# Up-projections of a mixture of experts as three one-pass float32r products of exact halves, with smaller rings and a new order of parts

**Trace summary.** One profiled execution on the slowest core, in us unless ns is written; L12 is line 12 of the kernel. 1 busy time (PEld: TensorE's weight loads), 2 busy tenths in 40 slices (PEclk: granted clock), 3 DMA queues, 4 the chain that ended last, 5 costly groups with the idle time before them and its releaser, 6 DMA issues.

```text
span 593.6 us, 10888 instructions
## 1 busy us (share of the span) xinstructions
PE 521.2 (88%) x3891; PEld 326.8 (55%) x3904; DVE 376.4 (63%) x816; ACT 362.5 (61%) x707; POOL 280.4 (47%) x535
## 2 busy tenths in 40 slices
PE   5587989899998998999999899999998999997664
PEld 2243455566564666675756465664646575674532
DVE  3465746566777676578658667677587267727554
ACT  5036454457674849567675747685576566755643
POOL 3959724455356345562635345462433452454230
PEclk9989979999999999999999899999999999999699
DMA  6968521222232221414140501331130221005000
GB/s 176 191 187 238 127 71 45 77 55 68 59 102 65 63 51 33 119 29 112 33 112 12 133 12 31 103 87 45 52 71 15 64 62 46 11 24 147 11 9 20
DMA packets 66446, 43.99 MB, mean 74 GB/s; under 512 B 36616, under 2 KB 61064, under 8 KB 66392
## 3 DMA queue, kind: packets, MB, share of 16 engines
q1 hardware_dynamic: 60064, 37.56, 24.5%
q10 hardware_dynamic: 6328, 5.73, 3.6%
HBM read 30.49 MB, written 12.39 MB: 72 GB/s over the span
## 4 chain that ended last, share of the span: by engine, by line
PE 59%; ACT 19%; DVE 14%; POOL 3%; issue 2%; DMA 2%; ACTq 0%; POOLq 0%; SPq 0%; DVEq 0%
PE big L650 19%; PE small L683 9%; ACT PA L878 6%; PE small L629 4%; DVE neg_maxA L1202 3%; PE small L748 2%; PE big L602 2%; PE small L796 2%; PE small L587 2%; PE big L719 2%; PE small L766 2%; PE big L413 2%; PE big L724 2%; DVE qscale L1189 1%; ACT z L954 1%
## 5 line engine op out<-in xcount | busy, mean ns | idle before, releaser
L1202 DVE TENSOR_REDUCE neg_maxA<-big 128x8 f32<-128x1024 f32 x64 | 76.7, 1216 | 23.6 <-PE big L602 23.1
L902 ACT ACTIVATE tB<-big,route_half 128x128 f32<-128x128 f32 x128 | 36.6, 370 | 73.3 <-PE big L650 73.3
L1106 POOL TENSOR_TENSOR vB<-vB,route_c 128x512 f32<-128x512 f32 x32 | 33.6, 1052 | 86.2 <-DVE vB L1261 85.8
L878 ACT ACTIVATE PA<-big 128x1024 f32<-128x1024 f32 x64 | 63.7, 1034 | 13.2 <-PE big L617 12.7
L650 PE MATMUL big<-w1T,xTB 128*128 128x512 f32 x128 | 64.5, 628 | 3.7 <-DVE vB L1254 3.7
L683 PE MATMUL small<-w2T,hTB 128*128 128x256 f32 x288 | 65.6, 382 | 1.0 <-ACT hTB L915 0.7
L650 PE MATMUL big<-w3T,xTB 128*128 128x512 f32 x128 | 60.3, 593 | 0.0
L683 PEld LDWEIGHTS small<-w2T,hTB 128*128 128x128 f32 x288 | 53.7, 190 | 9.4 <-issue 1.8
L1114 POOL TENSOR_SCALAR_AFFINE_SELECT PC<-PC 128x1024 f32<-128x1024 f32 x32 | 35.1, 1102 | 28.2 <-ACT PC L878 28.2
L1202 DVE TENSOR_REDUCE neg_maxC<-big 128x8 f32<-128x1024 f32 x32 | 38.4, 1213 | 15.0 <-PE big L724 14.9
L1222 DVE SCALAR_TENSOR_TENSOR tB<-tB,big 128x512 f32<-128x512 f32 (+1 forms) x48 | 26.2, 546 | 26.1 <-ACT tB L902 25.9
(11 more groups left out here) (194 smaller groups left out, 1197.8 us busy)
## 6 DMA issues: line engine op xcount, KB each, us to landing
parts_qA<-QP SPq DMA_DIRECT2D x16, 192.0 KB, 2.4
QA<-parts_qA SPq DMA_DIRECT2D x32, 96.0 KB
parts_kC<-KPC SPq DMA_DIRECT2D x16, 192.0 KB, 2.1
KC<-parts_kC SPq DMA_DIRECT2D x16, 192.0 KB, 2.9
parts_qC<-QPC SPq DMA_DIRECT2D x16, 192.0 KB, 2.1
QC<-parts_qC SPq DMA_DIRECT2D x16, 192.0 KB, 2.9
x<-in_x SPq DMA_DIRECT2D x16, 128.0 KB, 2.6
QA<-parts_qA SPq DMA_DIRECT2D x32, 64.0 KB
```

What stands on the lines that cost most here:

```text
L878: return op(dst[:, 8 * j:8 * (j + 1), :], ps[:].rearrange("p (h t) -> p h t", t=P), ACT.Exp, scale=scale).then_inc(S[name], 1)
L902: ins = op(tB[:, (e0 + i) * HID:(e0 + i + 1) * HID], ps[:, i * HID:(i + 1) * HID], ACT.Tanh, scale=rt["half"][:, e0 + i:e0 + i + 1])
L1106: g.tensor_tensor(hB[:, sl].rearrange("p (e h) -> p e h", e=4), vB[:, sl].rearrange("p (e h) -> p e h", e=4), rt["c"][:, e0:e0 + 4].unsque ...
L1202: v.tensor_reduce(dst[:, 8 * j:8 * (j + 1)], ps[:].rearrange("p (h t) -> p h t", t=P), FREE, ALU.max, negate=True).then_inc(S[name], 1)
```

**Old kernel.**

- median of three executions: 596.72 us (594.95 to 598.55)
- span of the profiled execution: 593.6 us
- busy share of TensorE, its weight loads: 88%, 55%
- busy share of VectorE, ScalarE, GpSimd: 63%, 61%, 47%
- mean granted TensorE clock: 0.975 of full
- HBM: 30.49 MB read, 12.39 MB written, 72 GB/s over the span

**Task.**

```python
x = x + xattn0(layernorm(x), ctx, ctx)     # A: 32 query heads of 8, 8 key heads, softmax
x = x + ffn0(layernorm(x), ...)            # B: mixture of 8 experts, top 2, and a shared one
x = x + xattn1(layernorm(x), ctx, Wq, Wkv, Wout)   # C: 16 heads of 16, causal
x = x + ffn1(layernorm(x), w1, w2)         # D: 256 -> 1024 -> 256, quantised, gelu

# ffn0, the part that the change touches
scores = sigmoid(xf @ gate_w.T);  top 2 of scores + bias
h = silu(rin @ w1[e].T) * (rin @ w3[e].T)          # rin = xf * score, for each chosen expert e
routed += h @ w2[e].T
shared = silu(xf @ sw1.T) * (xf @ sw3.T) @ sw2.T
```

**Change tried.** The two operands of the up-projections are split into a high half (the number rounded to float32r by ScalarE's copy) and a low half (the number less its high half, VectorE). A product is then three float32r products: high by high, high by low, low by high. The weights' halves are made once in the head, by new parts H.0 to H.4 (ScalarE) and L.0 to L.4 (VectorE); the rows' halves in B1 of each tile. The weights are loaded to places that are used later by others (w1 and w3 to KC and QC, the gate's to the end of PA). B2 is one product of 264 columns instead of two of 136 and 128.

```diff
-        w_ab = [sb(f"w{n}T", [P, DC, E * HID]) for n in (1, 3)]
-        w_sg = sb("sw1T_gateT", [P, DC, HID + E])
-        w_s3 = sb("sw3T", [P, DC, HID])
+        w_hi = [sb(f"w{n}T_hi", [P, DC, E * HID], F32R) for n in (1, 3)]
+        w_lo = [sb(f"w{n}T_lo", [P, DC, E * HID], F32R) for n in (1, 3)]
+        g_hi = sb("sw1T_gateT_sw3T_hi", [P, DC, GATED], F32R)
+        g_lo = sb("sw1T_gateT_sw3T_lo", [P, DC, GATED], F32R)
...
-            def experts(s, u, wa, wb, na, nb, ready=None):
-                ps, full = s.fill()
-                if ready:
-                    s.wait(*ready)
-                for w, n, o in ((wa, na, 0), (wb, nb, BANK)):
-                    for c in range(DC):
-                        last = mm(ps[:, o:o + n], xTB[u][:, c, :], w[c], start=(c == 0), stop=(c == DC - 1))
-                last.then_inc(full, 1)
+            def product(s, t, u, out, hi, lo, first=False):
+                for c in range(DC):
+                    mm(out, xTB_hi[u][:, c, :], hi[c], start=(c == 0), stop=False)
+                    mm(out, xTB_hi[u][:, c, :], lo[c], start=False, stop=False)
+                if first:
+                    s.wait("xlB", t)
+                for c in range(DC):
+                    last = mm(out, xTB_lo[u][:, c, :], hi[c], start=False, stop=(c == DC - 1))
+                return last
...
+                product(s, t, u, ps[:, 0:GATED], [g_hi[:, c, :] for c in range(DC)], [g_lo[:, c, :] for c in range(DC)], True)\
+                    .then_inc(full, 1)
...
+            def four_experts(s, t, u, cols):
+                ps, full = s.fill()
+                for i in range(2):
+                    last = product(s, t, u, ps[:, i * BANK:(i + 1) * BANK], [w_hi[i][:, c, cols] for c in range(DC)],
+                                   [w_lo[i][:, c, cols] for c in range(DC)])
+                last.then_inc(full, 1)
...
+            def H(s, t, u, j):
+                if j == 0:
+                    act.wait_ge(w_in["gate"], 16 * 3)
+                    op(g_hi[:], g_raw, ACT.Copy).then_inc(S["w_hi"], 1)
+                else:
+                    if j == 1:
+                        act.wait_ge(w_in["up"], 16 * 2)
+                    i, c = divmod(j - 1, DC)
+                    op(w_hi[i][:, c, :], w_raw[i][:, c, :], ACT.Copy).then_inc(S["w_hi"], 1)
...
+            def LO(s, t, u, j):
+                dve.wait_ge(S["w_hi"], j + 1)
+                if j == 0:
+                    v.tensor_tensor(g_lo[:], g_raw, g_hi[:].bitcast(F32), ALU.subtract).then_inc(S["w_lo"], 1)
+                else:
+                    i, c = divmod(j - 1, DC)
+                    v.tensor_tensor(w_lo[i][:, c, :], w_raw[i][:, c, :], w_hi[i][:, c, :].bitcast(F32), ALU.subtract)\
+                        .then_inc(S["w_lo"], 1)
...
+            def B1(s, t, u):
+                ps = s.seen()
+                s.wait("xTB", t)
+                v.tensor_tensor(xTB_lo[u][:].rearrange("p c t -> p (c t)"), ps[:, 0:D],
+                                xTB_hi[u][:].bitcast(F32).rearrange("p c t -> p (c t)"), ALU.subtract).then_inc(S["xlB"], 1)
```

```diff
+            if i >= KA_RING:
+                eng.wait_ge(S["PA"], 4 * KCHUNK * (i - KA_RING + 1))
...
             def X_(s, t, u):
-                sp.dma_start(X[:, t, :], a["x"][t]).then_inc(x_in[t], 16)
+                if t >= X_RING:
+                    s.landed("stored", t - X_RING)
+                sp.dma_start(X[:, t % X_RING, :], a["x"][t]).then_inc(x_in[t], 16)
...
+            def KO(s, t, u):
+                sp.wait_ge(S["w_lo"], 5)
+                for x in KC:
+                    sp.dma_start(x[K1:KM, :, :], onesb[0:KM - K1, :].unsqueeze(1).broadcast_to([KM - K1, H1, P])).then_inc(S["k_ones"], 16)
...
-                transpose(bf(ps)[0:2 * H0, 0:P], nm2A[:].rearrange("p c i h -> p (c i h)"), identb[:]).then_inc(full, 1)
+                transpose(bf(ps)[:, 0:P], nm2A[:], identb[:]).then_inc(full, 1)
...
-        vB = sb("vB", [P, NE * HID])
-        hB = vB
+        vB = hB = tB
...
-                    for x in KC:
-                        after_fills()
-                        filled(g.memset(x[K1:KM, :, :], 1.0))
```

All five orders are new. Their first lines, before and after (SyncE, ScalarE, VectorE), and the fillers:

```diff
-        K/0 A1/0 X/2 A1r/0 V/0 A1/1 X/3 A1r/1 S2/0 V/1 C0/0 A1/2 X/4 K/1 A3/0 Kr/1 C2.1/0 A3/1 C2r.1/0 A1r/2 A1/3
+        C0/0 X/2 X/3 X/4 C0/1 X/5 V/0 X/6 X/7 K/0 A1/0 S2/0 A1r/0 A1/1 A1r/1 A1/2 V/1 A3/0 A1/3 A3/1 A1r/2 K/1 X/8
...
-        W.0/0 A0/0 A1/0 A0/1 S1.0/0 S1.1/0 A1/1 Kr/0 W.1/0 W.2/0 A0/2 A1/2 W.3/0 S2.0/0 S2.1/0 A3/0 A0/3 C2.1/0
+        W.0/0 W.3/0 A0/0 W.2/0 A1/0 A0/1 S1.0/0 S1.1/0 Kr/0 H.0/0 A1/1 W.1/0 A0/2 H.1/0 A0/3 H.2/0 A1/2 H.3/0 A0/4
...
-        A0/0 K/0 A0/1 A0/2 S1.0/0 A2.0/0 SF.0/0 A2.1/0 A0/3 A2.2/0 A2.3/0 A2.0/1 A2.1/1 SF.1/0 A2.2/1 A2.3/1 A0/4
+        A0/0 A0/1 A0/2 K/0 A0/3 A0/4 A0/5 A0/6 A0/7 L.0/0 S1.0/0 A2.0/0 A2.1/0 A2.2/0 A2.3/0 SF.0/0 A2.0/1 A2.1/1
...
-    A1/1:4 S1.0/0:3 A2.0/0:22 A2.2/0:3 A2.3/0:3 A2.0/1:6 A2.2/1:3 A2.3/1:3 S2.0/0:4 A4.0/0:3 A5.0/0:4 A4.0/1:6
-    A6.0/0:3 A2.0/2:3 A2.2/2:3 C9/15:3 D2/14:1 D1/15:2 D3/14:5 D4/14:4
+    A1/0:9 A2.0/0:8 D3/14:5
```

More of the change, by code:

```diff
@@ L19 @@
 BF16 = mybir.dt.bfloat16
+F32R = mybir.dt.float32r
 ALU = mybir.AluOpType
@@ L50 @@
 KCHUNK = 4
+KA_RING = 2
+X_RING = 12
 KROWS = 3 * HD0 + 2
 E, HID = 8, 128
+SG = HID + E
+GATED = SG + HID
 NE = E + 1
@@ L318, in build @@
         oA = two("oA", [P, D])
-        xTB = two("xTB", [P, DC, P])
+        xTB_hi = two("xTB_hi", [P, DC, P], F32R)
+        xTB_lo = two("xTB_lo", [P, DC, P], F32R)
         eB = sb("gate_exp", [P, E])
@@ L427, in seen, with guarded, after @@
                 return rings[which][uses[which][self.tile, self.part][0] % len(rings[which])]
+            def guarded(self, engine):
+                return f"{engine}:{self.part}/{self.tile}" in GUARDS
+            def after(self, part, tile):
+                which = PARTS[part][0]
+                use, size = uses[which][tile, part][0], len(rings[which])
+                self.eng.wait_ge(full[which][use % size], use // size + 1)
             def go_on(self, part):
@@ L730, in C5 @@
                 s.wait("nm2C", t)
-                transpose(bf(ps)[0:2 * H1, 0:P], nm2C[:].rearrange("p i h -> p (i h)"), identb[:]).then_inc(full, 1)
+                transpose(bf(ps)[:, 0:P], nm2C[:], identb[:]).then_inc(full, 1)
             def C6(s, t, u, j):
                 ps, full = s.fill()
+                if t == 0 and j == 0:
+                    pe.wait_ge(S["k_ones"], 32)
                 if j == 0:
@@ L881, in A4 @@
             def A4(s, t, u, j):
+                if s.guarded("scalar"):
+                    s.after("A5.1", t - 1)
+                if t == 0 and j == 3:
+                    act.wait_ge(S["w_lo"], 1)
                 exps(s, j, PA, float(HD0) ** -0.5, "PA")
@@ L889, in B1 @@
                 ps = s.read()
[L890 removed]
+                op(xTB_hi[u][:].rearrange("p c t -> p (c t)"), ps[:, 0:D], ACT.Copy).then_inc(S["xTB"], 1)
             def B2(s, t, u):
@@ L923, in C2 @@
                 ps = s.read()
+                if s.guarded("scalar"):
+                    s.after("C7", t - 2)
                 op((qTC, kTC)[j][u][:].rearrange("p m t -> p (m t)"), ps[:, 0:D], ACT.Copy)
@@ L1089, in C4 @@
                 s.before("mTC", t)
-                two_parts(s, t, nmC[u][:], [nm2C[:, i, :] for i in range(2)], "nm2C")
+                two_parts(s, t, nmC[u][:], [nm2C_parts[:, i, :] for i in range(2)], "nm2C")
             def A6(s, t, u):
                 s.wait("oA", t, 2)
-                g.tensor_tensor(X[:, t, :], X[:, t, :], oA[u][:], ALU.add).then_inc(S["x1_done"], 1)
+                g.tensor_tensor(X[:, t % X_RING, :], X[:, t % X_RING, :], oA[u][:], ALU.add).then_inc(S["x1_done"], 1)
             def B3(s, t, u):
@@ L1166, in stats_of @@
             def stats_of(s, t, stage):
-                chain(s, t, v.bn_stats(stats[stage][t % 2][:], X[:, t, :]))
+                chain(s, t, v.bn_stats(stats[stage][t % 2][:], X[:, t % X_RING, :]))
                 v.bn_aggr(mv[stage][:, t, :], stats[stage][t % 2][:]).then_inc(S[f"mv{stage}"], 1)
```

321 lines of the change are left out of this document (170 added, 151 removed), and 2 rows, old and new, of the table PARTS.

**Predicted.** TensorE was taken to bound the middle stage (94% busy), after a latency-bound head. Profiled 593.6 - 27 - 2.5 + 3 - 4 = 563.1 us, with the median of runs 3.1 above: 566 us, range 552 to 584.

**Outcome.** Faster: a run takes 6.8% less time than it did.

The changed kernel takes **555.98 us** (median of 4 runs, 553.24 to 558.15) beside 596.42 us (594.95 to 598.55) for the kernel before: a ratio of 0.932, 95% interval 0.928 to 0.937. The forecast was 566 us with a range of 552 to 584. The total lies in the range; the shares that were to make it up do not hold, and most of what follows is about that.

What follows compares the result with a forecast made beforehand.

Steps and rivals of the forecast that it cites:

- B3, B4 and B2: Up-projections in the middle: cheaper float32r matmuls save 2.04 us a tile, 32.6 over 16, 83% on the path: -27 us.
- The first rival: Middle: ScalarE and VectorE take over as bound, half of the passes' gain remains; 580 us, or 576 with the head's; chance 0.20.
- Faster passes, late consumers: Middle: vB, which frees the four-expert buffers, comes late; with the low half of x +3 us (0 to +14).
- Weight loads: Up-projections: loads grow from 24 to 30 a tile but stay hidden under the passes, 0.
- A3 and C5: Transposes of the negated maxima, widened to 128 columns: shorter pause before the next matmul, -2.5 us (at best -3.5, worst nothing).
- Low half of x: One more VectorE subtraction of 0.42 us a tile, mostly covered behind four matmuls; its cost was put into the +3.
- The head: KC fills and fillers leave the chain (-3.6 and -2.4), added delay +2 (0 to +5): -4 us, from +3 to -10.
- The sign that I named for being wrong: Head: a first A2 after 26 us without an earlier first B2 would show the forecast wrong.
- Rings: Shared places and later reads of x and keys: waits fall on work long done or with slack, 0.
- The new order in the middle and the tail: Tail: same parts in nearly the same order, less 10 fillers, 0 within 2 us; the middle's order had no term.
- the new order and head give more: Rival: all of 32.6 and 3.5, and 10 in the head, are gained, below 553 us; chance 0.05.

Runs made afterwards that it cites:

- the kernel with loads late: Changed kernel with gate, w1 and w3 loads behind the first keys' read, gate's low half behind tile 0's A2, f2's load behind QA's first read: 555.3 us.

**Why the prediction was right, and where it was not.**

From the profiled 593.6 us to 553.3 are 40.3 us; the forecast had 30.5 of them, by these steps.

- **B3, B4 and B2, -27.** Right in kind: 24 records a tile, one pass each, neither at two cycles a column nor issued as float32. Two sizes were off. I took 0.216 us for 512 columns from the bf16 row and 0.112 for 264; they are 0.227 and 0.122. By these distances the 32.6 us are 27.5 (1.44 us a tile in B3 and B4, 0.28 in B2). Against float32 products of the new shape, where B2 is already one product of 264 columns, TensorE is busy 25.7 us less. And I took 83% of it to be on the path, the share of L650's busy time that lay on the chain before; it is 18.8 / 25.7 = 0.73, and 14.6 / 22.2 = 0.66 in the middle alone. That share is a slope at one point: it is 0.80 for 33 us of work added to the changed kernel and 0.45 for 33 taken away. The first rival (other engines take over) is right in its direction, and what it takes is a quarter to a third, not half.
- **Faster passes, late consumers, +3.** 7.5 us more idle time of TensorE. This and the 83% count the same thing twice in part; taken together, -27 and +3 were -24 and measured -18.8 by the medians.
- **Weight loads, 0.** Right. 188 ns loads lie inside the 0.227 us rhythm (190 ns before). The list of what overlaps in the section "The mechanism" of the Trainium skill's "TensorE: Matmul & The Clock Gate" lets a load overlap only a matmul on other rows; the trace disagrees here too. The same section also lets a load into the background weight buffer go ahead, and that the trace doesn't contradict, so the 18 us of that rule follow from the list alone.
- **A3 and C5, -2.5.** The pause became shorter, as predicted from the rows, but what its removal gives (1.0 us by the medians) can't be told from nothing, nor from the 2.5. I had put it on the path with no row that said it was there.
- **Low half of x, 0.** Right for the order that the change has (no wait of TensorE for it), wrong as a property of the operation: set elsewhere TensorE waits some 20 us for it.
- **The head, -4.** Wrong in sign: the first B2 is 1.9 us later. The KC fills are off the chain, as said. But the delay, "+2 (0 to +5)", was 9.1 us at the first A2: it had the wait for the gate weights in it but no time in which ScalarE stands in issuing loads (the only issue that I priced was one of 0.34 us), and ScalarE stood up to 3.53 us in one. And the fillers that I counted as removed pieces of the chain, a gain of 2.4 us, went with a higher clock: without them the head of the kernel before is 3.8 us longer, not shorter. The sign that I named for being wrong, a first A2 after 26 us without an earlier first B2, is what came.
- **Rings, 0.** In keeping with the runs in the new order, as part of a remainder of 1.0 us, give or take 3.
- **The new order in the middle and the tail, 0.** This step failed. "The tail has the same parts in nearly the same order" was written of the tail, and the middle got no term at all, while its rows held the room: 29.5 us idle in the earlier trace rows and stretches at half clock. The order alone took 13.5 us of that idle time, 6.5 us of busy time (at most 3.4 of them by the clock) and 2.9 us of tail: with its losses in the head 19 us, half of the whole result. I had reasoned that 94% busy is a bound; much of the missing 6%, and some of the busy time, were what an order could still get.

The rival "the new order and head give more" named the order, at 0.05, but gave it no size of its own. The total came out within the range because errors of opposite sign met. The forecast's -30.5 us, plus 5.2 that products and late consumers gave less, 2.5 for the transposes, 5.8 for the head (+1.8 for -4), and less the 23.0 us of the order in the middle and the tail, make -40.0, where the two spans differ by 40.3. The terms come from different pairs of kernels, so the close fit is partly chance. The measured terms without the order's 23.0 us would have made about 579 us, near the upper end of the range, and with them it is 556, near the lower: that the range held a term which the sum had at nothing is luck.

**What to carry to other kernels.**

Price a new order of work as a term of its own: the idle time of the busiest engine and what its clock drops cost in a stage tell how much room there is, and the old kernel in the new order tells how much of it the order takes. The share of a saving that reaches the end fell here as the engine's work fell, so take it smaller for the second half of a large saving. When work is moved earlier in a head, follow it to the first step of the bounding stage, not to the first step of all, and count the time that an engine stands in issuing loads.

**What the runs showed of the hardware.**

- A float32r matmul of 512 columns starts 0.227 us after the one before and one of 264 columns 0.122, where bf16 ones of 512 and 256 start 0.216 and 0.109 apart and float32 ones of 512 take two records, 0.43 us.
- w1's records come 0.230 to 0.236 us apart (medians of its three lines), w3's 0.227; no run here says why.
- One issue of a load on ScalarE's queue took 0.46 us for f1, the first weights, and 3.53 us for sw1T, behind f1, w1 and w3; in the kernel with loads late the one behind w3 took 4.54.
- A full 128-column bf16 transpose has a median length of 219 ns, and the next matmul starts 0.088 us after it in the median of 16 (0.028 to 0.15 for most); one of 64 columns has 243 ns and 0.174 us.
- Fillers raise the granted clock of a head (0.73 without, 0.95 with them in the kernel before), but with them the changed kernel's first B2 came 2.8 us later; that they stand in the way of its matmuls there is my reading and wasn't tried by itself.
